# A scan, layernorm and mixture-of-experts block: another program order in the first stage, row stores issued by SyncE, and one array of rows instead of two

### Which function is being tuned?

```python
# x: (8, 512, 256); w1: (8, 256, 1024); w2: (8, 1024, 256); all fp32
def attn(x, a, b, w_out, b_out):
    y = associative_scan(y_t = tanh(a) * y_(t-1) + b * x_t)   # along the 512 positions
    return einsum('btd,ed->bte', y, w_out) + b_out
def ffn(x, router_w, w1, w2):
    probs = softmax(x @ router_w.T)                  # 8 experts
    top_w, top_i = top_k(probs, 2); top_w /= sum(top_w)
    h = gelu(x @ w1[e]); y = h @ w2[e]               # exact gelu, for each expert e
    return sum over the two experts of top_w * y
x = layernorm(x + attn(x, ...))                      # no scale or offset, eps 1e-5
out = layernorm(x + ffn(x, ...))
```

### What was edited?

ScalarE's loop over the chunks now does, after the copy of the next chunk, the second normalisation and the square of the previous chunk, then the deviations and the first normalisation of its own. VectorE scans both halves of the next chunk before it takes statistics, takes them tile by tile with a semaphore of their own, and waits for `norm_done` tile by tile. SyncE issues the stores of both row arrays, in between the loads of x and of the weights. The second array `acc_rows` and the copy into it are gone: the results of the experts are added into `xs_rows` itself, once its stores are complete.

```diff
--- before.py
+++ after.py
@@ -73,7 +73,7 @@
     straight(range(hi, n + deepest))
 
 
-def build(nc, x, a, b, w_out, b_out, router_w, w1, w2, out, xh_rows, xs_rows, acc_rows, w_rows):
+def build(nc, x, a, b, w_out, b_out, router_w, w1, w2, out, xh_rows, xs_rows, w_rows):
     B, S, D = x.shape
     E, _, H = w1.shape
     N = B * S
@@ -100,9 +100,8 @@
 
     x_c = x.rearrange("b (p i) d -> b p i d", p=P)
     out_c = out.rearrange("b (p i) d -> b p i d", p=P)
-    xs_c = xs_rows.rearrange("(c p i) n -> c p i n", c=B, p=P)
+    xs_c = xs_rows[0:N, :].rearrange("(c p i) n -> c p i n", c=B, p=P)
     xh_c = xh_rows.rearrange("(c p i) n -> c p i n", c=B, p=P)
-    acc_c = acc_rows[0:N, :].rearrange("(c p i) n -> c p i n", c=B, p=P)
     w_c = [w1.rearrange("e (c p) h -> e p c h", p=P), w2.rearrange("e (c p) n -> e p c n", p=P)]
 
     with ExitStack() as ctx:
@@ -260,6 +259,7 @@
         xT_copied = sem("xT_copied")
         scan_done = sem("scan_done")
         res_done = sem("res_done")
+        stat_done = sem("stat_done")
         mv_done = sem("mv_done")
         std_done = sem("std_done")
         scaled = sem("scaled")
@@ -268,7 +268,6 @@
         lo_done = sem("lo_done")
         xs_stored = pair("xs_stored", SR)
         xh_stored = pair("xh_stored", HR)
-        acc_copied = sem("acc_copied")
         w1_loaded = pair("w1_loaded", E)
         w2_loaded = pair("w2_loaded", E)
         sq_done = sem("sq_done")
@@ -335,6 +334,14 @@
                 place = wbuf[m][:, e + 1, :].rearrange("p (c n) -> p c n", c=w_c[m].shape[2])
                 sp.dma_start(place, w_c[m][e]).then_inc(loaded[e], 16)
 
+            def store_xs(c):
+                sp.wait_ge(norm_done, FT * (c + 1))
+                sp.dma_start(xs_c[c], xs[c % SR]).then_inc(xs_stored[c % SR], 16)
+
+            def store_xh(c):
+                sp.wait_ge(lo_done, c + 1)
+                sp.dma_start(xh_c[c], xhl[c % HR]).then_inc(xh_stored[c % HR], 16)
+
             load_x(0)
             load_x(1)
             sp.wait_ge(wo_loaded, 16)
@@ -344,18 +351,23 @@
                 load_x(c)
                 load_w(0, c - XR + 1, w1_loaded)
                 load_w(1, c - XR, w2_loaded)
-            for e in range(B - XR + 1, E):
-                load_w(0, e, w1_loaded)
-            for e in range(B - XR, E - 2):
-                load_w(1, e, w2_loaded)
+                if c > XR:
+                    store_xs(c - XR - 1)
+                    store_xh(c - XR - 1)
+            load_w(0, B - XR + 1, w1_loaded)
+            for c in range(B - XR - 1, B):
+                store_xs(c)
+                store_xh(c)
+                if c == B - XR - 1:
+                    load_w(0, E - 1, w1_loaded)
+                elif c == B - XR:
+                    load_w(1, E - 3, w2_loaded)
             for r in range(HR):
                 sp.wait_ge(xh_stored[r], 16 * (B // HR))
             load_w(1, E - 2, w2_loaded)
             for r in range(SR):
                 sp.wait_ge(xs_stored[r], 16 * (B // SR))
             load_w(1, E - 1, w2_loaded)
-            sp.dma_start(acc_rows[0:N, :].rearrange("(p r) n -> p (r n)", p=P),
-                         xs_rows.rearrange("(p r) n -> p (r n)", p=P)).then_inc(acc_copied, 16)
             sp.wait_ge(wab_ready, 1)
             with nc.allow_non_contiguous_dma(reason="runs of four weights"):
                 for k in range(K):
@@ -468,14 +480,15 @@
 
             def scatter(j, u, half):
                 if j == 0:
-                    pool.wait_ge(acc_copied, 16)
+                    for r in range(SR):
+                        pool.wait_ge(xs_stored[r], 16 * (B // SR))
                     pool.wait_ge(dump_ready, 16)
                 if j >= 1:
                     pool.wait_ge(y_added, 32 * j)
                 pool.wait_ge(ys_ready, SUB * (j + 1))
                 for q in range(SUB):
                     nc.gpsimd.indirect_dma_start(
-                        out=acc_rows, out_offset=column(2, j, q),
+                        out=xs_rows, out_offset=column(2, j, q),
                         in_=ys[u][:, q, :], in_offset=None, compute_op=ALU.add).then_inc(y_added, 16)
 
             for r in range(HR):
@@ -640,14 +653,6 @@
                 for i in (2 * h, 2 * h + 1):
                     act.activation(xs[c % SR][:, i, :].rearrange("p (c q) -> p c q", c=DC), res_of(FT * c + i), ACT.Identity,
                                    bias=shift[u][:, i:i + 1], scale=rstd[u][:, i:i + 1]).then_inc(norm_done, 1)
-
-            def store_xs(c):
-                act.wait_ge(norm_done, FT * (c + 1))
-                act.dma_start(xs_c[c], xs[c % SR]).then_inc(xs_stored[c % SR], 16)
-
-            def store_xh(c):
-                act.wait_ge(lo_done, c + 1)
-                act.dma_start(xh_c[c], xhl[c % HR]).then_inc(xh_stored[c % HR], 16)
 
             act.dma_start(wo, w_out.rearrange("(c p) d -> p c d", p=P)).then_inc(wo_loaded, 16)
             act.dma_start(rw, router_w).then_inc(rw_loaded, 16)
@@ -675,19 +680,17 @@
                                       scale=ab[:, 1, dc:dc + 1])
             last.then_inc(param_ready, 1)
             act.wait_ge(zeros_made, 1)
-            act.dma_start(acc_rows[N:N + SL, :].rearrange("(k p) n -> p k n", p=P), zeros).then_inc(dump_ready, 16)
+            act.dma_start(xs_rows[N:N + SL, :].rearrange("(k p) n -> p k n", p=P), zeros).then_inc(dump_ready, 16)
             for c in range(B):
                 if c + 1 < B:
                     copy_xT(c + 1)
+                if c >= 1:
+                    normalise(c - 1, 1)
+                    square(0, c - 1, w1_loaded)
                 deviation(c, 0)
                 normalise(c, 0)
-                if c < B - 1:
-                    square(0, c, w1_loaded)
                 deviation(c, 1)
-                normalise(c, 1)
-                store_xs(c)
-                if c >= 1:
-                    store_xh(c - 1)
+            normalise(B - 1, 1)
 
             def split_high(m, e):
                 if e:
@@ -698,7 +701,6 @@
             square(0, E - 1, w1_loaded)
             act.wait_ge(gap_done, 1)
             act.activation(gap[:, :], gap[:, :], ACT.Exp, scale=1.0 / XS).then_inc(exp_done, 1)
-            store_xh(B - 1)
             square(1, 0, w2_loaded)
             act.wait_ge(ws_ready, 1)
             act.wait_ge(res_done, NT)
@@ -736,7 +738,7 @@
 
             act.wait_ge(all_added, 1)
             for c in range(B):
-                act.dma_start(rf[:, c * FT:(c + 1) * FT, :], acc_c[c]).then_inc(f_loaded[c], 16)
+                act.dma_start(rf[:, c * FT:(c + 1) * FT, :], xs_c[c]).then_inc(f_loaded[c], 16)
 
             def f_deviation(c):
                 u = c % 2
@@ -775,14 +777,16 @@
                                        data1=bank[dc][:, :], initial=0.0, op0=ALU.mult, op1=ALU.add
                                        ).then_inc(scan_done, 1)
 
-            def statistics(c, h):
+            def tile_stats(c, i):
                 u = c % 2
                 if c >= 2:
-                    dve.wait_ge(norm_done, FT * (c - 1))
-                for i in (2 * h, 2 * h + 1):
-                    dve.wait_ge(res_done, FT * c + i + 1)
-                    last = dve.bn_stats(stats[u][:, i, :], res_of(FT * c + i))
-                link(last)
+                    dve.wait_ge(norm_done, FT * (c - 2) + i + 1)
+                dve.wait_ge(res_done, FT * c + i + 1)
+                dve.bn_stats(stats[u][:, i, :], res_of(FT * c + i)).then_inc(stat_done, 1)
+
+            def aggregate(c, h):
+                u = c % 2
+                dve.wait_ge(stat_done, FT * c + 2 * h + 2)
                 for i in (2 * h, 2 * h + 1):
                     last = dve.bn_aggr(mv[u][:, i, :], stats[u][:, i, :])
                 last.then_inc(mv_done, 1)
@@ -834,11 +838,14 @@
             for c in range(B):
                 if c + 1 < B:
                     scan(c + 1, 0)
-                statistics(c, 0)
-                if c + 1 < B:
                     scan(c + 1, 1)
+                tile_stats(c, 0)
+                tile_stats(c, 1)
+                aggregate(c, 0)
+                tile_stats(c, 2)
                 scales(c, 0)
-                statistics(c, 1)
+                tile_stats(c, 3)
+                aggregate(c, 1)
                 scales(c, 1)
                 if c % 2 == 1:
                     choose((c - 1) * FT)
@@ -1011,8 +1018,7 @@
     B, S, D = inputs["L0_attn_x"].shape
     args.append(nc.dram_tensor("out", (B, S, D), F32, kind="ExternalOutput").ap())
     args.append(nc.dram_tensor("xh_rows", (B * S, 2 * D), F16, kind="Internal").ap())
-    args.append(nc.dram_tensor("xs_rows", (B * S, D), F32, kind="Internal").ap())
-    args.append(nc.dram_tensor("acc_rows", (B * S + 256, D), F32, kind="Internal").ap())
+    args.append(nc.dram_tensor("xs_rows", (B * S + 256, D), F32, kind="Internal").ap())
     args.append(nc.dram_tensor("w_rows", (2 * B * S, 1), F32, kind="Internal").ap())
     build(nc, *args)
```

### What did one profiled run look like?

How to read it: one execution, slowest core, us unless ns; L and a number is a source line. 1 busy time by engine, 2 the same in 40 slices (tenths; PEclk the granted TensorE clock), 3 DMA queues, 4 the chain that set the end, 5 groups by cost and what they waited for, 6 DMA issues and landing times.

```text
span 562.6 us, 12353 instructions
## 1 busy us (share of the span) xinstructions
PE 463.5 (82%) x3861; PEld 412.7 (73%) x3862; DVE 311.9 (55%) x650; ACT 243.4 (43%) x376; POOL 324.3 (58%) x285
## 2 busy tenths in 40 slices
PE   5968765261999898999999999999999999999300
PEld 4957654151788787888888888888888888888200
DVE  2484676991799885453453453453553553553083
ACT  3546445961776573332432432332333433433064
POOL 4222344105258888777676777676676776773433
PEclk9999797555999999999999999999999999999755
DMA  8998832776223354453463453453453453451394
GB/s 305 358 382 284 319 146 92 269 275 86 58 37 52 75 80 69 77 89 60 73 93 57 75 93 65 74 85 65 76 83 68 75 82 73 67 88 22 47 396 193
DMA packets 75113, 71.21 MB, mean 127 GB/s; under 512 B 47624, under 2 KB 65552, under 8 KB 75024
## 3 DMA queue, kind: packets, MB, share of 16 engines
q1 hardware_dynamic: 54128, 38.84, 23.5%
q0 software_dynamic: 16128, 18.93, 21.8%
q10 hardware_dynamic: 4832, 13.12, 6.0%
HBM read 39.11 MB, written 26.51 MB: 117 GB/s over the span
## 4 chain that ended last, share of the span: by engine, by line
PE 62%; DVE 12%; ACT 7%; DMA 7%; issue 5%; POOL 4%; ACTq 1%; SPq 1%; POOLq 0%; DVEq 0%
PE pool L604 10%; PE pool L602 10%; PE pool L603 10%; PE bank L583 5%; PE bank L584 5%; PE bank L585 5%; PE pool L583 5%; PE pool L585 5%; PE pool L584 5%; DMA arena<-xh_rows,idx 2%; ACT wbuf L750 2%; ACT wbuf L616 2%; DVE arena L774 2%; DMA arena<-arena 2%; POOL acc_rows L477 2%
## 5 line engine op out<-in xcount | busy, mean ns | idle before, releaser
L477 POOL DMA_INDIRECT acc_rows<-arena,idx x72 | 120.4, 1672 | 79.6 <-ACT arena L726 60.9
L951 DVE TENSOR_SCALAR arena<-arena,hs 128x512 f16<-128x512 f32 x144 | 70.8, 492 | 169.5 <-ACT arena L717 166.5
L602 PE MATMUL pool<-wbuf,arena 128*128 x576 | 157.0, 273 | 1.1 <-issue 1.1
L603 PE MATMUL pool<-wbuf,arena 128*128 x576 | 157.0, 273 | 0.0
L604 PE MATMUL pool<-wbuf,arena 128*128 x576 | 157.0, 273 | 0.0
L953 DVE SCALAR_TENSOR_TENSOR arena<-arena,hs 128x512 f16<-128x512 f32 x144 | 108.3, 752 | 5.1
L455 POOL DMA_INDIRECT arena<-xh_rows,idx x72 | 74.0, 1028 | 47.5 <-issue 44.7
L465 POOL DMA_INDIRECT wsl<-w_rows,idx x72 | 84.0, 1167 | 23.6 <-issue 21.0
L583 PE MATMUL bank<-arena,wbuf 128*128 128x256 f16 x288 | 79.7, 277 | 21.6 <-DMA arena<-arena 20.7
L726 ACT ACTIVATE arena<-pool,wsl 128x256 f32<-128x256 f32 x72 | 30.2, 471 | 145.6 <-PE pool L604 145.6
L584 PE MATMUL bank<-arena,wbuf 128*128 128x256 f16 x288 | 79.7, 277 | 0.0
(11 more groups left out here) (155 smaller groups left out, 602.3 us busy)
## 6 DMA issues: line engine op xcount, KB each, us to landing
wbuf<-L_ffn_w SPq DMA_DIRECT2D x16, 1024.0 KB, 9.0
arena<-L_attn_x SPq DMA_DIRECT2D x8, 512.0 KB, 4.5
xh_rows<-wbuf ACTq DMA_DIRECT2D x8, 512.0 KB, 3.6
wbuf<-acc_rows ACTq DMA_DIRECT2D x8, 512.0 KB, 6.5
out<-wbuf SPq DMA_DIRECT2D x8, 512.0 KB, 2.6
xs_rows<-arena ACTq DMA_DIRECT2D x4, 512.0 KB, 4.4
xs_rows<-wbuf ACTq DMA_DIRECT2D x4, 512.0 KB, 4.8
arena<-xh_rows,idx POOLq DMA_INDIRECT x72
```

The source lines that it names most:

```text
L477: nc.gpsimd.indirect_dma_start(out=acc_rows, out_offset=column(2, j, q), in_=ys[u][:, q, :], in_offset=None, compute_op=ALU.add).then_inc( ...
L602: pe.matmul(o, hh[u][:, hc, c], w_hi, start=(hc == 0), stop=False)
L603: pe.matmul(o, hh[u][:, hc, c], w_lo, start=False, stop=False)
L951: dve.tensor_scalar(hi, g[:, q, :], hs[:, 0:1], None, ALU.mult).then_inc(hh_done, 1)
```

### How fast was the old version?

| | before |
|---|---|
| time, median of 3 runs | 563.92 us (562.31 to 564.61) |
| profiled execution, its own time | 564.46 us |
| its span in the profile | 562.6 us |
| busy: TensorE (PE) | 463.5 us, 82% |
| busy: VectorE (DVE) | 311.9 us, 55% |
| busy: ScalarE (ACT) | 243.4 us, 43% |
| busy: GpSimd (POOL) | 324.3 us, 58% |
| chain that ended last | PE 62%, DVE 12%, ACT 7%, DMA 7%, issue 5%, POOL 4% |

### What happened to the run time?

Faster: a run takes 3.1% less time than it did.

| | before | after |
|---|---|---|
| time, median | 564.26 us (562.31 to 564.86, 4 runs) | 547.08 us (546.1 to 547.45, 4 runs) |
| ratio, 95% interval | | 0.9692 (0.9673 to 0.9711) |
| profiled execution, its own time | 564.46 us | 546.1 us |
| its span in the profile | 562.6 us | 544.0 us |

The kernel became 17.2 us faster (564.26 - 547.08). The profiled spans differ by 18.6 us. From the page of the kernel after: the busy times, the granted clock and the DMA share in 40 slices of the span, and the shares of the chain.

A forecast was written before the change was run, and what follows sets the result against it. The prediction took ScalarE-VectorE handovers to bound the first stage. Three pairs saving 4 us each give 12 us, the start perhaps 1, with the part after the last choice unchanged: 552 us, range 546 to 559.

The forecast's parts named there:

- The first stage is bound by the handing to and fro between ScalarE and VectorE, not by an engine: First stage: time goes in passing one chunk between ScalarE and VectorE; PE is busy only 8.30 of 10.10 us.
- The square and the last normalisation under VectorE's scans: ScalarE's chunk loop: the previous chunk's square (1.89 us) and last normalisation move into VectorE's scan and statistics time.
- Both scans ahead of the statistics, which lets TensorE project a chunk earlier: VectorE's chunk loop: both scans precede the statistics, so TensorE can project a chunk earlier; no separate size given.
- About 18.5 us for a pair of chunks, with VectorE and the choice as the tighter chain, so 3 x 4 us of gain, and perhaps 1 at the start: First stage: pairs fall from 22.56 to about 18.5 us, 11.8 with the choice plus 6.5; about three pairs save 12 us.
- The 8.30 us a chunk that the forecast took for TensorE: First stage: TensorE's assumed work per chunk, 8.30 us, said to leave little gain beyond VectorE's chain.
- The stores leave ScalarE's path, about 1 us a chunk: ScalarE's chunk loop: store issues no longer delay the next chunk's copy, about 1 us a chunk.
- The copy of rows that goes is worth nothing: After the last choice: the removed copy lay under VectorE's placement, off the chain, so its gain is 0.
- The fear that stores on SyncE hold up the loads, 572 us: SyncE's queues: waiting for low halves delays x and weight loads 4 us in each of five chunks; slower: chance 0.05.

### Why was the prediction right in its direction and its range, and wrong in one of its steps?

What was measured: 564.26 us became 547.08 us, 17.2 us less; forecast were 552 us, with a range of 546 to 559.

The main cause is ScalarE's program order, and in it the place of the weight's square. With ScalarE's order alone put back the kernel took 562.1 us, so 15.0 of the 17.2 us hang on it. With only a chunk's last normalisation put back ahead of the next copy it took 550.5 us, which leaves 11.6 us to the square (1.9 us, once a chunk); the traces and the ratios give 12.0 and 9.8. In its old place, between the two normalisations, VectorE sat idle 2.5 us for the deviation behind it, and everything that follows on VectorE, the choice of experts and the next scan, came later. In its new place it runs while VectorE scans. Read from the traces, all the waits of VectorE from 20 us on:

| kernel | time, us | last choice starts, us | VectorE waited for deviations, us | and for the copy of the next chunk, us |
|---|---|---|---|---|
| before | 564.3 | 96.06 | 16.8 | 8.2 |
| after, ScalarE's order put back | 562.1 | 94.01 | 18.4 | 5.0 |
| after, only the last normalisation put back | 550.5 | 82.01 | 6.0 | 5.0 |
| after | 547.1 | 77.25 | 6.7 | 1.2 |
| after, VectorE's order put back | 540.6 | 72.55 | 6.2 | 1.2 |

A part of the gain came by way of TensorE's clock: its mean granted clock in the three pairs of chunks was 0.92, 0.85 and 0.88 before and 1.00, 0.90 and 1.00 after, as its idle times of up to 4 us between chunks went. Before, the chain that ended last ran through transposes of one chunk that took 1.71 us (from 65.62 on), where they take 0.87 us at a granted clock of 1.00. How large this part is was not separated. The two orders and their combinations, all with the stores on SyncE and one array:

| | VectorE's old order | VectorE's new order |
|---|---|---|
| ScalarE's old order | 559.6 us | 562.1 us |
| ScalarE's new order | 540.6 us | 547.1 us |

Step by step:

- *The first stage is bound by the handing to and fro between ScalarE and VectorE, not by an engine.* Right. The whole difference of the two profiled spans, 18.6 us, lies in that stage: the last choice of experts starts 18.8 us earlier (96.06 to 77.25).
- *The square and the last normalisation under VectorE's scans.* Right: the square's move is worth 10 to 12 us and the normalisation's 3 to 5.
- *Both scans ahead of the statistics, which lets TensorE project a chunk earlier.* This is the step that failed, and in its sign. With VectorE's old order, and all else of the change kept, the kernel took 540.6 us, 6.5 us less than the change; on ScalarE's old order VectorE's new order cost 2.5 us too (562.1 against 559.6). TensorE did get its work earlier, and was never idle in the first pair, but VectorE set the pace there. In the old order the second scan runs while ScalarE takes the first deviation, which leaves two tiles' statistics to cover the second one. In the new order one tile's is left, so that VectorE waited 0.66 us there and not 0.36, and a chunk without a choice took 5.97 us from scan to scan against 5.52. And in the second pair it let the choice start only 1.63 us ahead of GpSimd's split of the rows, not 2.61, and the choice then held VectorE 5.15 us against 3.22. Both ways are read from the traces; no run took GpSimd's work away or split VectorE's order in two.
- *About 18.5 us for a pair of chunks, with VectorE and the choice as the tighter chain, so 3 x 4 us of gain, and perhaps 1 at the start.* VectorE's chain did set the pace, and the gain was put too small. The pairs took 15.09, 17.09 and 14.82 us in place of 22.57, 22.27 and 17.70, which is 15.5 us, and the start gave 3.3 us. The sum took the last pair for as long as the others (17.70 us it was, as its last chunk has no next one to scan), which on its own made the gain look larger, and took 5.2 us for the choice. That was the duration beside GpSimd's split (4.9 us up to the next scan); where they hardly meet, the choice holds VectorE 3.3 us. The 8.30 us a chunk that the forecast took for TensorE was the busy time of a stretch with 46 matmuls, where a chunk has 40; TensorE needed 7.0 us a chunk.
- *The stores leave ScalarE's path, about 1 us a chunk.* Less than this: where the old order held, stores and array alone gave about 5 us in all (559.6 us, ratio 0.991 with 0.988 to 0.994), for eight chunks. In the new order the stores given back to ScalarE cost 3.7 us (550.8 us).
- *The copy of rows that goes is worth nothing.* Right. From the last choice to the first gather it was 30.61 us before and 30.60 after. Two kernels with the stores on ScalarE and the new orders took 549.9 us with the copy and 550.8 without, which is within their spread.
- *The fear that stores on SyncE hold up the loads, 572 us.* It didn't come. No load of x stands in the chain of this stage, and the DMA share was 1.01 and 1.05 in the first two pairs; the queues were as full as feared and TensorE was busy for 15.09 of 15.09 us of the first all the same. One store held SyncE 7.2 us in the second pair, and one 7.4 us with VectorE's old order, in the fastest kernel of all.

That the time fell into the range is in part luck. Without the step that failed, with VectorE's old order, it was 540.6 us, below the range's 546: the gain of the rest was put too small, and the loss that VectorE's new order brings was not seen; the two errors offset each other in part.

### What carries over to other kernels?

Where two engines hand one piece of work to and fro in fixed program order, put the long independent instruction (here a square of 1.9 us) where the other engine has its own long work, never between two short answers that the other waits for; that was worth 10 to 12 us here. An interleaving that looks like a delay, as a scan between statistics and scales, may be what hides the partner's answer, so try each engine's new order by itself: this change without VectorE's new order gives 540.6 us where the whole gives 547.1. And a duration in a profile is that of its neighbours too: before it goes into a sum, look at what ran beside it.

### What did the runs show of the hardware?

VectorE's instructions with two tensors as inputs waited for GpSimd: the SCALAR_TENSOR_TENSOR of 128x64 took 0.22 us with GpSimd idle, 0.52 us beside its cast and 1.20 us beside its TENSOR_TENSOR, of which one takes about 1.15 us (2.27 us for two); the TENSOR_TENSOR of 128x64 that takes 0.23 us alone took 0.82 to 0.96 beside the latter. The TENSOR_REDUCE, with one input, stayed at 0.22 us beside either. The Trainium skill, page "SBUF — State Buffer", section "Who interferes with whom", says that a VectorE instruction with two SBUF inputs contends with a GpSimd instruction that reads SBUF, that the port pair they share is an exclusive lock whose loser is decided by issue order, and that `tensor_reduce` never contends on trn2. The trace agrees: by that rule the SCALAR_TENSOR_TENSOR takes at most its own 0.22 us and one GpSimd instruction of 1.15 us, and it took 1.20 us.

TensorE's granted clock was 1.00 in the pair in which it was busy 15.09 of 15.09 us. In the second pair, in which it stood idle 2.2 us (about 49.6 to 51.8), the mean was 0.90, and the projection's first matmul pair took 1.24 us behind the idle time, where it took 0.63 before: 1.2 GHz in place of 2.4. In the kernel before the same pair of matmuls took 1.24 us too, behind 3.87 us of idle time (to 62.37), and with VectorE's old order, where no gap in TensorE's work from the first choice to its last projection was over 0.4 us, the clock was 1.00 in all three pairs.
